# Self-attention: softmax's division moved to the output, values packed, projections on alternating banks

## The diff under test

The probabilities stay undivided. The reciprocals of all 16 heads' sums are taken once for a batch, spread to 32 columns per head by a copy (widen), transposed by 8 TensorE transpositions (turn_rden), and multiply the transposed output (normalise). The high part of the output then comes from VectorE, the low part from GpSimd, each in two pieces. The high and low parts of the values of one head lie side by side (v_pack), so that one 65-column stationary tile meets the high and the low part of the probabilities: four matmuls for a head instead of six; their halves are added afterwards (low_rows, out_sum), which also adds the product of the two low parts. The query and key projections, the transpositions, the value projections and unite alternate between both banks and all stand in even slots; the transpositions of the queries and keys move from slots 6, 8, 9, 11 to 6, 8, 10, 12, and the high part of queries and keys goes from ScalarE to VectorE, one slot later. The wait for x1's fill and the order of VectorE's work in a slot change too.

```diff
         stack = sb("stack", [3 * S, 2, HC, C, T], F32R)
-        v_hi = sb("v_hi", [P, 2, TT, D], F32R)
-        v_lo = sb("v_lo", [P, 2, TT, D], F32R)
+        low = sb("low", [S, 2, 2 * T])
+        v_pack = sb("v_pack", [P, 2, TT * HEADS * 2 * S + 2], F32R)
+        v_parts = [v_pack[:, par, 0:TT * HEADS * 2 * S].rearrange("p (t h s) -> p t h s", t=TT, h=HEADS) for par in range(2)]
         nmax = sb("nmax", [P, 4, 2])
-        den = sb("den", [P, 4, 2])
-        rden = sb("rden", [P, 4, 2])
+        den = sb("den", [P, 2, TT, HEADS])
+        rden = sb("rden", [P, TT, HEADS])
         prob = sb("prob", [P, 4, 3 * P])
         pT_hi = sb("pT_hi", [P, 2, 3 * P], F32R)
         pT_lo = sb("pT_lo", [P, 2, 3 * P], F32R)
-        oT_hi = sb("oT_hi", [P, 2, C, T], F32R)
-        oT_lo = sb("oT_lo", [P, 2, C, T], F32R)
+        out = sb("out", [P, 2, C, T])
+        oT_hi = sb("oT_hi", [P, C, T], F32R)
+        oT_lo = sb("oT_lo", [P, C, T], F32R)
...
-        OUT_SLOTS = {7: 0, 9: 1, 11: 2, 13: 3, 15: 4, 1: 5, 3: 6, 5: 7}
-        QK_SLOTS, QK_BANK = (0, 2, 4, 6), (0, 1, 0, 1)
-        U_SLOTS, U_BANK = (8, 10), 1
-        TURN_SLOTS, TURN_BANK = (6, 8, 9, 11), 0
-        V_SLOTS, V_BANK = (12, 14), (1, 0)
+        OUT_SLOTS = {6: 0, 8: 1, 10: 2, 12: 3, 14: 4, 0: 5, 2: 6, 4: 7}
+        SUM_SLOTS = {7: 0, 9: 1, 11: 2, 13: 3, 15: 4, 1: 5, 3: 6, 5: 7}
+        QK_SLOTS, R_SLOTS, TURN_SLOTS = (0, 2, 4, 6), (2, 4), (6, 8, 10, 12)
+        U_SLOTS, U_BANK = (10, 12), (1, 0)
+        V_SLOTS, V_BANK = (8, 14), (0, 1)
         STACK = 16 * 6
...
+            def out_lo(hj, par, k):
+                pool.wait_ge(s_ohi, 2 * (2 * hj + par) + k + 1)
+                cs = slice(2 * k, 2 * k + 2)
+                pool.tensor_tensor(oT_lo[:, cs], out[:, par, cs], oT_hi[:, cs].bitcast(F32), ALU.subtract).then_inc(s_olo, 1)
...
-                for s in range(HEADS if here else 13):
+                for s in range(HEADS if here else 15):
                     if proj and s == 0:
                         pool.wait_ge(s_v, 2 * i + 2)
+                    if proj and s in (1, 3, 11, 15):
+                        split_x(hj + 1, par, (1, 3, 11, 15).index(s))
                     if proj and s - 1 in QK_SLOTS:
                         normalise(*after(hj, par), QK_SLOTS.index(s - 1))
-                    if proj and s - 1 in TURN_SLOTS:
-                        split_qk(*after(hj, par), TURN_SLOTS.index(s - 1))
-                    if proj and s in (9, 11, 14, 15):
-                        split_x(hj + 1, par, (9, 11, 14, 15).index(s))
+                    if prev and s in (4, 6):
+                        out_lo(*before(hj, par), (4, 6).index(s))
+                    if proj and s - 1 in (7, 9, 10, 12):
+                        split_qk(*after(hj, par), (7, 9, 10, 12).index(s - 1))
                     if prev and s - 2 in U_SLOTS:
...
-            def affine(hj, par, g, later=True):
+                act.activation(PB[g % 2][:], PB[g % 2][:], ACT.Square, scale=float(S) ** -0.5).then_inc(s_sq, 1)
+            def affine(hj, par, g):
                 n = 2 * hj + par
-                t, qk = g // 2, g % 2
+                qk = g % 2
                 act.wait_ge(s_qkT, 4 * n + g + 1)
-                act.activation(qkn[:, g], PB[TURN_BANK][:], ACT.Identity, bias=cols[:, 2 * qk + 1:2 * qk + 2],
+                act.activation(qkn[:, g], PB[g % 2][:], ACT.Identity, bias=cols[:, 2 * qk + 1:2 * qk + 2],
                                scale=cols[:, 2 * qk:2 * qk + 1]).then_inc(s_val, 1)
-                act.wait_ge(s_val, 4 * n + g + 1)
-                if g == 0 and later:
-                    for r in range(HC):
-                        act.wait_ge(s_stack[r], STACK * n)
-                act.activation(qkT_hi[:, qk, :, t * P:(t + 1) * P], qkn[:, g].rearrange("p (c t) -> p c t", c=C),
-                               ACT.Copy).then_inc(s_qkhi, 1)
             def value_hi(hj, par, t):
                 n = 2 * hj + par
                 act.wait_ge(s_v, 2 * n + t + 1)
-                act.activation(v_hi[:, par, t], PB[V_BANK[t]][:], ACT.Copy).then_inc(s_vhi, 1)
-            def exponent(g, slot):
+                act.activation(v_parts[par][:, t, :, 0:S], heads(PB[V_BANK[t]]), ACT.Copy).then_inc(s_vhi, 1)
+            def exponent(g, par, s):
+                slot, h = s % 4, head_of(s)
                 act.wait_ge(s_mx, g + 1)
                 act.activation(prob[:, slot, 0:2 * P], SB[slot % 2][:, 0:2 * P], ACT.Exp, bias=nmax[:, slot, 1:2],
-                               accum_out=den[:, slot, 1:2])
+                               accum_out=den[:, par, 1, h:h + 1])
                 act.activation(prob[:, slot, 2 * P:3 * P], SB[slot % 2][:, 2 * P:3 * P], ACT.Exp, bias=nmax[:, slot, 0:1],
-                               accum_out=den[:, slot, 0:1]).then_inc(s_exp, 1)
+                               accum_out=den[:, par, 0, h:h + 1]).then_inc(s_exp, 1)
             def prob_hi(g, k):
                 act.wait_ge(s_pt, g + 1)
                 act.activation(pT_hi[:, k], PT[k][:, 0:3 * P], ACT.Copy).then_inc(s_phi, 1)
-            def out_hi(hj, par, p):
+            def low_rows(hj, par, p):
                 act.wait_ge(s_o, 8 * (2 * hj + par) + p + 1)
-                place, src = of_pair(oT_hi, par, p)
-                act.activation(place, src, ACT.Copy).then_inc(s_ohi, 1)
+                act.activation(low[:, p % 2], OB[p % 2][S:2 * S, :], ACT.Copy).then_inc(s_low, 1)
...
+            def qk_hi(hj, par, g, later=True):
+                n = 2 * hj + par
+                t, qk = g // 2, g % 2
+                dve.wait_ge(s_val, 4 * n + g + 1)
+                if g == 0 and later:
+                    for r in range(HC):
+                        dve.wait_ge(s_stack[r], STACK * n)
+                dve.tensor_copy(qkT_hi[:, qk, :, t * P:(t + 1) * P],
+                                qkn[:, g].rearrange("p (c t) -> p c t", c=C)).then_inc(s_qkhi, 1)
...
-            def divide(g, slot):
-                dve.wait_ge(s_exp, g + 1)
-                dve.reciprocal(rden[:, slot], den[:, slot]).then_inc(s_rden, 1)
-                dve.wait_ge(s_rden, g + 1)
-                for t, cs in ((1, slice(0, 2 * P)), (0, slice(2 * P, 3 * P))):
-                    last = dve.tensor_scalar(prob[:, slot, cs], prob[:, slot, cs], rden[:, slot, t:t + 1], None, ALU.mult)
-                last.then_inc(s_pn, 1)
+            def reciprocals(hj, par):
+                dve.wait_ge(s_exp, 16 * (2 * hj + par + 1))
+                dve.reciprocal(rden[:], den[:, par]).then_inc(s_rden, 1)
+            def widen(hj, par):
+                dve.wait_ge(s_rden, 2 * hj + par + 1)
+                dve.wait_ge(s_store[par], 16 * (hj + 1))
+                dve.tensor_copy(x1_sb[:, par].rearrange("p t (h s) -> p t h s", h=HEADS),
+                                rden[:].unsqueeze(3).broadcast_to([P, TT, HEADS, S])).then_inc(s_wide, 1)
             def prob_lo(g, k):
                 dve.wait_ge(s_phi, g + 1)
                 dve.tensor_tensor(pT_lo[:, k], PT[k][:, 0:3 * P], pT_hi[:, k].bitcast(F32), ALU.subtract).then_inc(s_plo, 1)
-            def out_lo(hj, par, p):
-                dve.wait_ge(s_ohi, 8 * (2 * hj + par) + p + 1)
-                (place, src), (high, _) = of_pair(oT_lo, par, p), of_pair(oT_hi, par, p)
-                dve.tensor_tensor(place, src, high.bitcast(F32), ALU.subtract).then_inc(s_olo, 1)
+            def out_sum(hj, par, p):
+                dve.wait_ge(s_low, 8 * (2 * hj + par) + p + 1)
+                rows, c = slice(S * (p // 2), S * (p // 2) + S), 2 * (p % 2)
+                dve.tensor_tensor(out[rows, par, c:c + 2].rearrange("p c t -> p (c t)"), OB[p % 2][0:S, :], low[:, p % 2],
+                                  ALU.add).then_inc(s_sum, 1)
+            def normalise(hj, par, k):
+                dve.wait_ge(s_rT, 2 * (2 * hj + par) + k + 1)
+                dve.wait_ge(s_sum, 8 * (2 * hj + par) + 7 + k)
+                cs = out[:, par, 2 * k:2 * k + 2].rearrange("p c t -> p (c t)")
+                dve.tensor_tensor(cs, PB[k][:], cs, ALU.mult).then_inc(s_on, 1)
+            def out_hi(hj, par, k):
+                dve.wait_ge(s_on, 2 * (2 * hj + par) + k + 1)
+                cs = slice(2 * k, 2 * k + 2)
+                dve.tensor_copy(oT_hi[:, cs], out[:, par, cs]).then_inc(s_ohi, 1)
...
-                for s in range(HEADS if here else 15):
+                for s in range(HEADS):
+                    if s in SUM_SLOTS and (prev or s > 5) and (here or s <= 5):
+                        out_sum(*((hj, par) if s > 5 else before(hj, par)), SUM_SLOTS[s])
+                    if prev and s - 1 in R_SLOTS:
+                        normalise(*before(hj, par), R_SLOTS.index(s - 1))
+                    if prev and s - 1 in U_SLOTS:
+                        residual(*before(hj, par), U_SLOTS.index(s - 1))
                     if here:
                         row_max(16 * (2 * hj + par) + s, s % 4)
-                    if (prev or s >= 1) and (here or s < 1):
```

(164 more changed lines are left out.)

7 lines of the change are left out of this document (2 added, 5 removed).

## What the kernel has to compute

```python
k = _ln((x @ Wk.T).reshape(b, t, h, s), kln_w, kln_b)
q = _ln((x @ Wq.T).reshape(b, t, h, s), qln_w, qln_b)
v = (x @ Wv.T).reshape(b, t, h, s)
dot = jnp.einsum('bqhs,bkhs->bhqk', q, k) * scalefactor
attn = jax.nn.softmax(jnp.where(causal, -jnp.inf, dot), axis=-1)
out = jnp.einsum('bhqk,bkhs->bqhs', attn, v).reshape(b, t, e)
return out @ Wu.T
...
x = _layernorm(x + _L0_attn_ref(x, ...), axis=-1)
```

## The kernel as it stood

| what | value |
|---|---|
| median of 3 executions | 4380.39 us |
| the profiled execution: its time, its span | 4382.45 us, 4380.7 us |
| granted TensorE clock, mean over the span, and from 200 to 1400 us | 0.982, 1.00 |
| TensorE busy, 200 to 1400 us | 1120.51 us |
| VectorE busy, 200 to 1400 us | 1061.04 us |
| ScalarE busy, 200 to 1400 us | 877.28 us |
| GpSimd busy, 200 to 1400 us | 694.95 us |
| VectorE L442, scaling of the probabilities, 128x256 and 128x128 | 442 and 415 ns each |
| VectorE L439, reciprocal | 158 ns |
| ScalarE L357, affine; L363, high part of queries and keys | 773 and 633 ns |
| GpSimd L299, low part of queries and keys | 1298 ns |
| TensorE L572, three transpositions of one head, start to start of the next matmul | 0.27 us |
| DMA L234, a_stack, issue to landing | 2.5 us |
| TensorE idle on VectorE's residual (a_x_sb L462), 200 to 1400 us | 48.1 us, 48 times |

### One profiled run, no edit

The page is one execution under the profiler, slowest core; times in us unless marked ns, Lnnn a source line. Parts: engine busy times, 40 slices in busy tenths (PEclk is TensorE's granted clock), DMA queues, the critical chain, the costliest instruction groups (busy, mean ns, idle before and its releaser), DMA issues. The chain is left out here.

```text
span 4380.7 us, 84722 instructions
## 1 busy us (share of the span) xinstructions
PE 4015.9 (92%) x26560; PEld 3515.2 (80%) x26560; DVE 3132.5 (72%) x7202; ACT 2575.3 (59%) x7152; POOL 2197.3 (50%) x2335
## 2 busy tenths in 40 slices
PE   5999999999999987999999999999959999999998
PEld 4888888888888875888888888888848888888887
DVE  5888888888888886788778778778844444444444
ACT  4777777777777763444444444444436666666665
POOL 5556555565555632455455555545534444444443
PEclk9999999999999998999999999999969999999999
DMA  3443344333443333444454454454431111111111
GB/s 106 102 97 86 86 99 107 96 86 86 101 109 92 86 82 121 110 118 103 109 123 103 107 125 103 102 128 104 100 107 32 36 41 36 43 36 36 41 36 39
DMA packets 156248, 379.27 MB, mean 87 GB/s; under 512 B 32212, under 2 KB 36948, under 8 KB 154388
## 3 DMA queue, kind: packets, MB, share of 16 engines
q1 hardware_dynamic: 156196, 378.62, 34.2%
HBM read 126.84 MB, written 50.86 MB: 41 GB/s over the span
## 5 line engine op out<-in xcount | busy, mean ns | idle before, releaser
L1625 DVE TENSOR_TENSOR e_diff<-e_recon_bank,e_xT 128x512 f32<-128x512 f32 x512 | 333.1, 689 | 598.7 <-PE e_recon_bank L47 580.8
L966 ACT ACTIVATE r_sT_hi<-r_scores 128x384 fp32r<-128x384 f32 x512 | 251.7, 492 | 687.3 <-DVE r_scores L1077 687.3
L1577 ACT ACTIVATE e_diff<-e_diff,e_dcol 128x256 f32<-128x256 f32 x1024 | 510.5, 501 | 220.8 <-DVE e_diff L1625 220.8
L373 ACT ACTIVATE a_prob<-a_scores,a_nmax 128x256 f32<-128x256 f32 x512 | 242.4, 473 | 289.1 <-DVE a_nmax L435 289.0
L442 DVE TENSOR_SCALAR a_prob<-a_prob,a_rden 128x256 f32<-128x256 f32 (+1 forms) x1024 | 394.7, 427 | 18.1
L45 PE MATMUL a_proj<-a_w_hi,a_xt_hi 128*128 128x512 f32 x768 | 322.0, 419 | 74.9 <-DVE a_w_lo L524 33.0
L1077 DVE TENSOR_TENSOR r_scores<-r_scores,r_mtab 128x256 f32<-128x256 f32 x512 | 218.5, 427 | 236.1 <-PE r_scores L1236 235.9
L307 POOL TENSOR_TENSOR a_rstd<-a_var,a_power 128x16 f32<-128x16 f32 x128 | 373.1, 2915 | 10.0
L1540 POOL TENSOR_TENSOR e_h_hi<-e_h,e_ones 128x256 fp32r<-128x256 f32 x256 | 159.2, 622 | 419.9 <-ACT e_h L1570 419.9
L45 PE MATMUL e_recon_bank<-e_h_hi,e_dec_hi 128*128 128x256 f32 x1024 | 295.6, 289 | 33.9 <-POOL e_h_lo L1542 33.8
L45 PE MATMUL a_out<-a_pT_hi,a_v_hi 128*128 128x256 f32 (+1 forms) x1024 | 290.8, 284 | 29.8 <-DVE a_oT_lo L452 17.7
(11 more groups left out here) (219 smaller groups left out, 14587.7 us busy)
## 6 DMA issues: line engine op xcount, KB each, us to landing
a_stack<-a_qkT_hi SPq DMA_DIRECT2D x512, 128.0 KB, 2.5
r_stack<-r_qkT_hi SPq DMA_DIRECT2D x512, 128.0 KB, 2.6
r_xbuf<-x SPq DMA_DIRECT2D x65, 512.0 KB, 7.7
a_stack<-a_qkT_lo SPq DMA_DIRECT2D x256, 128.0 KB, 2.5
r_stack<-r_qkT_lo SPq DMA_DIRECT2D x256, 128.0 KB, 2.4
a_xt_raw<-xT SPq DMA_DIRECT2D x33, 512.0 KB, 6.1
r_ct_raw<-ctxT SPq DMA_DIRECT2D x33, 512.0 KB, 6.9
a_xtok<-x SPq DMA_DIRECT2D x32, 512.0 KB, 7.4
```

The lines of the kernel that those rows point to most:

```text
L373: act.activation(prob[:, slot, 0:2 * P], SB[slot % 2][:, 0:2 * P], ACT.Exp, bias=nmax[:, slot, 1:2], accum_out=den[:, slot, 1:2])
L966: act.activation(sT_hi[:, k], SB[k][:, 0:3 * P], ACT.Copy).then_inc(s_shi, 1)
L1577: last = act.activation(diff[:, k, c * T:(c + 1) * T], diff[:, k, c * T:(c + 1) * T], ACT.Square, bias=dcol[:, at:at + 1], accum_out=sq[:, ...
L1625: dve.tensor_tensor(diff[:, k], RB[k][:], xT[:, par, 2 * k:2 * k + 2].rearrange("p c t -> p (c t)"), ALU.subtract).then_inc(s_diff, 1)
```

## Timing with the edit

The kernel now needs 4.8% more time.

The kernel became slower: 4589.28 us (median of 4 executions, 4587.98 to 4590.82) against 4379.75 us before, a ratio of 1.048 with a 95% interval of 1.0462 to 1.0499. The forecast was 4275 us.

A forecast was written before the change was run, and what follows sets the result against it. TensorE sets self-attention's pace: 41.4 us of work, 1 of gaps and 4 of stack wait make a 46.4 us batch, 3.3 less than 49.7; 32 batches save about 105 us, giving 4275 us, range 4190 to 4345.

The forecast's parts named there:

- TensorE's own work falls from 44.3 to 41.4 us a batch: Self-attention batch: packed value matmuls save 0.23 us a head, 3.7 us a batch; eight added transpositions cost 0.7 us.
- VectorE no longer presses: Self-attention batch: VectorE loses about 1.0 us a head, gains about 6 us, dropping from some 43 to 33 us.
- One new wait I expect on the path.: Head 0's scores: TensorE waits about 4 us a batch for the stack, after the last query and key transposition moves later.
- The stack comes late by about 4 us.: Head 0's scores: stack ready 13.5 us after the last transposition, TensorE there after about 9.3 us; about 4 us waiting.
- With both banks in turn the old gaps should nearly close, to about 1 us.: TensorE in a self-attention batch: about 5.4 us of gaps, where a shared bank is being emptied, shrink to about 1 us.
- the prediction's sum without the stack wait: Self-attention, if the stack isn't late: a batch takes about 42.5 us and the kernel 4150 us.
- The way to the slower side: Stack 9 us late and the output's longer chain stalls unite: batch 50.5 us, kernel 4405 us; slower given 0.04.

## Looking back

### Why the prediction was wrong

The prediction was a gain of 105 us, 4275 us, and the kernel lost 209.5 us. The main cause, worth 170 us, is a part of the diff that the prediction never priced. The splits of the next but one batch's input into high and low parts moved from slots 9, 11, 14, 15 of GpSimd to 1, 3, 11, 15, ahead of the normalisation of queries and keys. The load of that input is issued only behind 24 stack transfers, a store and another load, so GpSimd stands about 20 us a batch at the split of slot 1, and the normalisations and the low parts of the output behind it come late. With the splits' slots alone put back the changed kernel took 4419.36 us instead of 4589.28; with the splits early but the load issued early too, 4422.98 us; with the early splits alone in the kernel before, 4458.17 us instead of 4376.68. GpSimd's wait of 20 us a batch stands in both kernels that have early splits and a late load, and in neither of the other two.

Point by point:

- **TensorE's own work falls from 44.3 to 41.4 us a batch.** The mechanism was right. Four value matmuls on packed values take 0.35 or 0.44 us, by what stands ahead, and six took 0.65 or 0.74: 0.30 us less, where 0.23 was forecast. From start to start the changed kernel's own work is 41.3 us: eight groups of twelve at 2.90, six sets of transpositions at 0.36, and slots of 1.01 us, 0.92 directly behind a group. That this meets 41.4 is partly luck: a group was read as about 2.8 us where the trace of before has 2.90 (596.88 to 599.78), 0.9 us too little a batch, and the slots were put about 1.1 us too high.
- **VectorE no longer presses.** Right: it was busy 44 us a batch before and 35 after. This gains only through TensorE's waits for it, which were 3.3 us a batch before (79.5 us from 200 to 1400 us) and 1.2 with the late splits.
- **"One new wait I expect on the path."** This is the step that failed. That wait was the one for the stack; there were two new ones, and the larger, for GpSimd, was missed. GpSimd doesn't occur in the prediction, so its waits were put at nothing without a reason; they cost TensorE 6.1 us a batch and the kernel 170 us. Its busy share was no warning (32 of 57 us a batch, and 29 of 50 before). What had to be read was the order of its queue against the landing time of the load, and both were in the trace of before (the load's issue, GpSimd's first normalisation, and in the last line the median time to landing):

```profile
616.99 0.35 SPq L217 DMA_DIRECT2D a_xt_raw<-xT  x1
...
615.78 0.22 POOL L305 TENSOR_TENSOR a_var<-a_var,a_eps 128x16 f32<-128x16 f32 x1 [10.77 <-DVE a_var L425]
...
a_xt_raw<-xT SPq DMA_DIRECT2D x33, 512.0 KB, 6.1
```

Issued at 616.99 us and 6.1 us on its way, the input lands 7.3 us after that normalisation began. Those lines alone say that a split in front of it holds it for over 7 us.

- **The stack comes late by about 4 us.** Head 0's scores wait for the stack of queries and keys, which DMA builds. Right in place and size: the low part's end was put at 7.4 us behind the last transposition and came at 7.5 (613.83 to 621.29 us), the scores at 13.5 and came at 13.2; the wait was 3.8 us a batch. Its price was mis-sized, because it was priced at its length alone. In the changed kernel TensorE's granted clock was at 0.50 for some microseconds behind 18 of 21 such waits, and the next matmuls cost 1.5 us more in the mean; with the splits late it was so behind all 24, at 2.3 us each. From there, leaving out the first group's transfers, and the wait with them, gained 148.8 us, 5.0 us a batch, though another wait of 1.0 us came up. Against 149 us for this and the 110 us that the rest of the change is worth, the kernel would have been slower even without the early splits: 4419 against 4377 us.
- **"With both banks in turn the old gaps should nearly close, to about 1 us."** Too small. In the kernel with late splits and without the first group's stack transfers, where both long waits are gone, TensorE's rows still name 3.5 us a batch: 1.3 for ScalarE's affine to empty a bank, 1.0 for the split input, 0.9 for the residual, 0.3 for the output's normalisation. The number in brackets counts from the end given for the matmul before, and so falls short: from start to start the affine's wait was 1.87 us (640.78 to 642.65) where 0.27 is usual, a gap of 1.60 where its row says 1.35. Read so, the gaps of that batch were 1.60, 1.25, 1.10, 0.47 and 0.28 us, 4.7 together. With 41.3 us of own work that is 46.0 of the 46.2 us which the batch took; the prediction's sum without the stack wait said 42.5.
- **The way to the slower side** named 9 us of waiting for the stack and a stall at unite, at 4405 us. The stack wait was 3.8 us and not 9. The stall at unite came, 3.5 us a batch, but through the late input and not through the length of the output's chain; that way's sum, 41.4 and 9 us for a batch of 50.5, left nothing for it. The kernel was 184 us slower still.

The change itself is sound where it acts on TensorE and VectorE. With the late splits and the high part of queries and keys left on ScalarE it took 4312.85 us, 64 us less than the kernel before.

### What to carry to other kernels

An engine at half load can still set the time: for every instruction that moves up in its order, ask when its input lands, and which independent work stands behind it. When a transfer is issued from a queue that first issues two dozen others, add the queue's time to that of the data: here the load was issued 17.1 us after the first stack transfer (621.42 to 638.56 us) and took about 6 us itself. And when TensorE is going to wait some microseconds in every pass, price the wait with the slower clock that can follow: with the splits late, 3.8 us of waiting cost 6.1 us; a wait of 2.15 us cost 1.5 us more in one batch and nothing more in the next.

### What the runs showed of the hardware

- A pause of TensorE can halve its clock for the matmuls behind it, but its length doesn't decide this alone. In the changed kernel, of 21 stack waits between 3.62 and 4.28 us from 200 to 1400 us, 18 were followed by matmuls at the lower clock and 3 were not. With the splits put back late, all 24 (3.76 to 3.89 us) were, for about 5 us each. With the high part of queries and keys on ScalarE too, the waits were 2.09 to 2.21 us, and the lower clock came behind every second one: behind one of 2.19 us it stayed at 1.00, behind the next, of 2.14 us, it was 0.53 and lasted over 3 us. In the kernel before with early splits, two waits of 2.07 us fell on either side (ending at 455.01 us, with 0.50 behind it, and at 666.92 us, with 1.00). A wait of 1.92 us in the changed kernel and one of 1.48 us in the kernel before left the clock at 1.00. The windows behind the waits of 2.19 and 2.14 us, then those behind one of 3.67 us in the changed kernel, which kept its clock:

```profile
593.00:595.00 2.00, 1.58 (x11) 1.41 (x12) 0.88 (x4) 0.74 (x2) 0.00 (x0) 1.00 0.92 203
...
642.00:644.00 2.00, 2.00 (x6) 1.53 (x5) 0.73 (x2) 1.77 (x6) 0.00 (x0) 0.53 0.93 211
...
398.00:400.00 2.00, 1.52 (x10) 1.40 (x11) 0.78 (x3) 0.68 (x2) 0.00 (x0) 1.00 0.93 205
400.00:402.00 2.00, 2.00 (x10) 1.54 (x10) 1.08 (x2) 1.21 (x5) 0.00 (x0) 1.00 0.92 211
```

- The Trainium skill describes a loop whose DMA wait in every pass makes the clock begin anew at half (TensorE: Matmul & The Clock Gate, HAM oscillation — how this bites in real kernels). With the splits late the stack wait is such a case, with 0.50 behind it in each of 24 batches, and without it the stage ran at 1.00; in the two kernels named above it came in part of the batches only.
- How long the slow clock lasts changes from batch to batch. In one batch of the changed kernel the wait at unite (3.06 us, ending at 605.84 us) was followed by all twelve matmuls at half rate (605.84 to 611.10 us, 5.26 us); in the next, a longer one (4.11 us, ending at 663.38 us) was followed by six slow ones and then fast ones, 4.18 us for the twelve. The same place in the program cost 2.4 us of clock in one batch and 1.3 us in the next.
